# Zeros of the second key and value buffers by transfer, and a new order of the steps

### What does this kernel compute?

```python
scale = t_emb @ w_scale
offset = t_emb @ w_offset
h = layer_norm(x) * scale + offset
q = h @ wq / jnp.sqrt(jnp.asarray(d, h.dtype))
q = q.reshape(b, l, NH, KD).transpose(0, 2, 1, 3)
k = (h @ wk).reshape(b, l, NH, KD).transpose(0, 2, 1, 3)
v = (h @ wv).reshape(b, l, NH, KD).transpose(0, 2, 1, 3)
q = rotary_pos_emb(q)
k = rotary_pos_emb(k)
logits = jnp.einsum('bhik,bhjk->bhij', q, k)
a = jax.nn.softmax(logits, axis=-1)
y = jnp.einsum('bhij,bhjv->bhiv', a, v)
y = y.transpose(0, 2, 1, 3).reshape(b, l, d)
x = x + y @ wo
h2 = layer_norm(x, mlp_ln_scale)
h2 = jax.nn.gelu(h2 @ w1) @ w2
return x + h2
```

### What was edited?

Until now the zeros of the second buffers (`k_spread[1]`, two halves, and `v_diag[1]`) were written by GpSimd and VectorE. They are now copied from a new array of zeros in DRAM by three transfers on the SyncE queue, behind the loads of `x` for steps 0 to 3 and ahead of `wo`, `w1`, `w2` and the loads of steps 4 to 7. VectorE now writes both halves of `k_spread[0]`. ScalarE's sums of the first residual give the negative mean, and GpSimd's normalising adds it where it subtracted the mean. The lists of all five engines are reordered, and some pieces move between engines: the rotation of the queries of step 0's first half and of step 7's, and the normalising of step 7's first half, from VectorE to GpSimd; the offsets of step 6 and of step 7's first half from GpSimd to VectorE; the last eviction of the normed residual from VectorE to ScalarE. The number of matmuls that only keep TensorE busy goes from 20 to 19.

```diff
-ZEROED = (1, 1)
+ZEROED = (1, LANDED)
...
             load_x(2)
             load_x(3)
+            for g in range(K_SLOTS // SLOTS):
+                sp.dma_start(k_spread[1][:, SLOTS * g:SLOTS * (g + 1), :],
+                             zeros[:, 0:SLOTS * ST_TOKENS].rearrange("p (j c) -> p j c", j=SLOTS)).then_inc(s_kzero[1][g], LANDED)
+            sp.dma_start(v_diag[1][:, :, :, :, :].rearrange("p t b h c -> p (t b h c)"), zeros).then_inc(s_vzero[1], LANDED)
             sp.dma_start(wo_sb[:, :], wo).then_inc(s_wo_w, LANDED)
...
             set_constants()
             set_warm()
-            zero_k_dve(1, 1)
+            zero_k_dve(0, 0)
             x_statistics(0, 0, 2)
             x_aggregate(0, 0, 2)
+            zero_k_dve(0, 1)
             x_statistics(0, 2, 4)
-            zero_k_dve(0, 0)
             x_aggregate(0, 2, 4)
...
             rotate_dve(0, 1, 2, 4)
-            rotate_dve(0, 0, 0, 2)
             modulate(2)
+            cosine_products(1, 0)
             swap_partners(1, 0)
-            cosine_products(1, 0)
             shift(0, 0)
...
-                    last = nc.gpsimd.tensor_scalar(xn2[:, t, :], x1_sb[:, ST * m + t, :], mean_of_residual(m, t),
-                                                   rstd[:, t:t + 1], ALU.subtract, ALU.mult)
+                    last = nc.gpsimd.tensor_scalar(xn2[:, t, :], x1_sb[:, ST * m + t, :], minus_mean(m, t),
+                                                   rstd[:, t:t + 1], ALU.add, ALU.mult)
...
             pool.wait_ge(s_const, 2)
-            zero_k_pool(0, 1)
-            zero_k_pool(1, 0)
             x_inv_sigma(0, 0, 2)
...
             normalise_pool(2)
-            zero_v(1)
+            rotate(0, 0, 0, 2)
             rotate(0, 0, 2, 4)
```

More of the change, by code:

```diff
@@ L47, in build @@
 def build(nc, x, cond, w_scale, w_offset, wqk, wv, wo, ln_scale, w1, w2, rope, identity,
+          zeros,
           out):
@@ L92, in build @@
         square_x = sb("square_x", [P, TILES, DIM])
-        mean_1 = sb("mean_1", [P, TILES])
+        negm_1 = sb("negm_1", [P, TILES])
         sumsq_1 = sb("sumsq_1", [P, TILES])
@@ L100, in build @@
         stats = sb("stats", [P, ST, 6])
+        negm = sb("negm", [P, ST])
         mv = sb("mv", [P, ST, 2])
@@ L228, in aggregated, with minus_mean @@
             return ST * sum(n not in XB for n in range(m)) + (hi if m >= 0 and m not in XB else 0)
-        def mean_of_residual(m, t):
+        def minus_mean(m, t):
             if m in XB:
-                return mean_1[:, ST * m + t:ST * m + t + 1]
-            return mv[:, t, 0:1]
+                return negm_1[:, ST * m + t:ST * m + t + 1]
+            return negm[:, t:t + 1]
         def mlp_taken(m, hi=ST):
@@ L311, in _ @@
             place_v(1)
+            place_k(2, 0)
             place_k(2, 1)
-            place_k(2, 0)
             place_v(2)
-            place_v(3)
             place_k(3, 0)
             place_k(3, 1)
+            place_v(3)
+            place_v(4)
             place_k(4, 1)
-            store(0, 0, 2)
-            store(0, 2, 4)
-            place_v(4)
             place_v(5)
@@ L324, in _ @@
             place_k(5, 0)
+            store(0, 0, 2)
+            place_k(6, 1)
             place_k(6, 0)
-            place_k(6, 1)
+            store(0, 2, 4)
+            store(1)
             place_v(6)
+            place_k(7, 1, 0, 2)
             place_k(7, 0, 0, 2)
-            place_k(7, 1, 0, 2)
             place_k(7, 1, 2, 4)
@@ L333, in _ @@
             place_v(7, 2, 4)
-            for m in range(1, 7):
+            for m in range(2, 7):
                 store(m)
@@ L482, in normalise_dve @@
                 last.then_inc(s_xn, hi - lo)
[L484 to L488, removed]
             def add_offset_dve(m, lo=0, hi=ST):
@@ L548, in _ @@
             rotate_dve(0, 1, 2, 4)
-            rotate_dve(0, 0, 0, 2)
             modulate(2)
+            cosine_products(1, 0)
             swap_partners(1, 0)
-            cosine_products(1, 0)
             shift(0, 0)
+            cosine_products(1, 1)
             swap_partners(1, 1)
-            cosine_products(1, 1)
             transpose_exp(0, 0)
@@ L566, in _ @@
             shift(1, 0)
+            swap_partners(2, 0)
             cosine_products(2, 0)
-            swap_partners(2, 0)
             shift(1, 1)
             transpose_y(0, 2, 4)
+            swap_partners(2, 1)
             cosine_products(2, 1)
-            swap_partners(2, 1)
             transpose_exp(1, 1)
@@ L578, in _ @@
             norm_statistics(0, 2, 4)
+            norm_aggregate(0, 2, 4)
             modulate(4)
-            norm_aggregate(0, 2, 4)
             transpose_y(1)
+            cosine_products(3, 0)
             swap_partners(3, 0)
-            cosine_products(3, 0)
             swap_partners(3, 1)
@@ L591, in _ @@
             transpose_exp(2, 0)
+            divide(2, 1)
             modulate(5)
-            divide(2, 1)
             divide(2, 0)
@@ L600, in _ @@
             transpose_y(2)
+            swap_partners(4, 1)
             mlp_residual(0, 2, 4)
-            swap_partners(4, 1)
             transpose_exp(3, 0)
@@ L605, in _ @@
             transpose_exp(3, 1)
-            modulate(6)
             divide(3, 0)
@@ L611, in _ @@
             cosine_products(5, 0)
+            modulate(6)
             swap_partners(5, 0)
             shift(4, 0)
+            swap_partners(5, 1)
             cosine_products(5, 1)
             transpose_exp(4, 1)
-            normalise_dve(7, 0, 2)
-            swap_partners(5, 1)
+            add_offset_dve(6)
             residual(3)
@@ L624, in _ @@
             modulate(7, 2, 4)
+            add_offset_dve(7, 0, 2)
+            swap_partners(6, 0)
             cosine_products(6, 0)
-            swap_partners(6, 0)
             residual(4)
@@ L630, in _ @@
             swap_partners(6, 1)
+            cosine_products(6, 1)
             transpose_exp(5, 0)
-            cosine_products(6, 1)
             transpose_exp(5, 1)
@@ L638, in _ @@
             swap_partners(7, 0)
+            cosine_products(7, 1)
             swap_partners(7, 1)
-            cosine_products(7, 1)
-            rotate_dve(7, 0, 0, 2)
             residual(5)
@@ L657, in _ @@
             norm_statistics(7, 0, 2)
+            transpose_exp(7, 1)
             norm_aggregate(7, 0, 2)
-            transpose_exp(7, 1)
             divide(7, 1)
@@ L664, in _ @@
             norm_aggregate(7, 2, 4)
-            evict_nT_dve(7, 2, 4)
             mlp_residual(7, 0, 2)
@@ L672, in zero_v @@
                 nc.gpsimd.memset(v_diag[u][:, :, :, :, :], 0.0).then_inc(s_vzero[u], 1)
-            def zero_k_pool(u, g):
-                nc.gpsimd.memset(k_spread[u][:, SLOTS * g:SLOTS * (g + 1), :], 0.0).then_inc(s_kzero[u][g], 1)
             def normalise_pool(m, lo=0, hi=ST):
@@ L734, in mlp_inv_sigma_sums @@
                 after(pool, b_n, done(m - 1, hi))
-                nc.gpsimd.tensor_tensor(msq_1[:, lo:hi], mean_1[:, k], mean_1[:, k], ALU.mult).then_inc(b_moments, hi - lo)
+                nc.gpsimd.tensor_tensor(msq_1[:, lo:hi], negm_1[:, k], negm_1[:, k], ALU.mult).then_inc(b_moments, hi - lo)
                 nc.gpsimd.tensor_scalar(sqeps_1[:, lo:hi], sumsq_1[:, k], 1.0 / DIM, EPS, ALU.mult,
@@ L778, in mlp_inv_sigma @@
                                         ALU.add).then_inc(b_veps, hi - lo)
+                nc.gpsimd.tensor_scalar(negm[:, lo:hi].unsqueeze(2), mv[:, lo:hi, 0:1], -1.0, 0.0, ALU.mult, ALU.add)
                 pool.wait_ge(b_veps, done(m, hi))
@@ L802, in _ @@
             normalise_pool(2)
-            zero_v(1)
+            rotate(0, 0, 0, 2)
             rotate(0, 0, 2, 4)
+            pool.wait_ge(s_mod, 2)
+            add_offset(2)
             x_inv_sigma_sums(3)
@@ L815, in _ @@
             rotate(2, 1)
+            add_offset(3)
             x_inv_sigma_sums(5)
@@ L820, in _ @@
             rotate(3, 1)
-            x_inv_sigma_sums(6)
             add_offset(4)
             rotate(3, 0)
+            x_inv_sigma_sums(6)
             normalise_pool(6)
@@ L826, in _ @@
             mlp_normalise(1)
+            add_offset(5)
             rotate(4, 1)
-            add_offset(5)
             rotate(4, 0)
             x_inv_sigma_sums(7, 0, 2)
-            add_offset(6)
+            normalise_pool(7, 0, 2)
             mlp_inv_sigma_sums(2)
@@ L836, in _ @@
             normalise_pool(7, 2, 4)
+            mlp_residual_pool(1)
             rotate(5, 0)
@@ L839, in _ @@
             mlp_normalise(3)
-            add_offset(7, 0, 2)
-            mlp_residual_pool(1)
             rotate(6, 1)
+            mlp_inv_sigma_sums(4)
             add_offset(7, 2, 4)
-            mlp_inv_sigma_sums(4)
+            mlp_residual_pool(2)
             mlp_normalise(4)
@@ L847, in _ @@
             rotate(7, 1, 0, 2)
+            rotate(7, 1, 2, 4)
+            rotate(7, 0, 0, 2)
             rotate(7, 0, 2, 4)
-            mlp_residual_pool(2)
-            rotate(7, 1, 2, 4)
```

(143 more changed lines are left out.)

4 lines of the change are left out of this document (removed).

### What did one profiled run look like?

One profiled execution on the slowest core, in us unless ns is written; L12 is line 12 of the kernel. 1 busy time (PEld: TensorE's weight loads), 2 busy tenths in 40 slices (PEclk: granted clock), 3 DMA queues, 4 the chain that ended last, 5 costly groups with the idle time before them and its releaser, 6 DMA issues. The chain is left out here.

```text
span 155.2 us, 5747 instructions
## 1 busy us (share of the span) xinstructions
PE 138.7 (89%) x2148; PEld 101.3 (65%) x2148; DVE 121.2 (78%) x210; ACT 109.0 (70%) x327; POOL 117.3 (76%) x182
## 2 busy tenths in 40 slices
PE   6787898797988869999999999969996999999992
PEld 5655466635646665767585768566854886958992
DVE  6779899999999799999998779956999775344021
ACT  4992624996982999449889939954498848984530
POOL 8978989989859898968798799895689107861910
PEclk9999999999999999999999999999999999999999
DMA  4996112310114210024311100122001126011231
GB/s 133 267 276 169 46 47 71 101 26 0 42 48 112 54 44 4 0 70 111 81 38 30 47 4 0 36 57 57 17 25 29 37 76 177 0 37 39 70 101 36
DMA packets 17788, 10.14 MB, mean 65 GB/s; under 512 B 2528, under 2 KB 16864, under 8 KB 17760
## 3 DMA queue, kind: packets, MB, share of 16 engines
q1 hardware_dynamic: 16816, 9.18, 21.9%
q10 hardware_dynamic: 944, 0.59, 1.4%
HBM read 3.21 MB, written 2.10 MB: 34 GB/s over the span
## 5 line engine op out<-in xcount | busy, mean ns | idle before, releaser
L1169 PE MATMUL bank_o<-w_sb,gelu 128*128 128x128 f32 x256 | 33.4, 278 | 0.0
L1169 PEld LDWEIGHTS bank_o<-w_sb,gelu 128*128 128x128 f32 x256 | 31.0, 191 | 3.7 <-issue 3.2
L1159 PE MATMUL bank_s<-nT,w1s_sb 128*128 128x512 f32 (+1 forms) x80 | 31.7, 515 | 0.8 <-ACT nT L944 0.8
L950 ACT ACTIVATE gelu<-bank_s 128x512 f32<-128x512 f32 (+1 forms) x40 | 19.2, 511 | 8.4 <-PE bank_s L1159 6.6
L938 ACT ACTIVATE expd<-shifted 128x1024 f32<-128x1024 f32 x16 | 16.9, 1056 | 8.9 <-DVE shifted L420 8.9
L427 DVE STREAM_TRANSPOSE eT<-expd 128x1024 f32<-128x1024 f32 x16 | 19.6, 1232 | 2.1 <-ACT expd L938 2.1
L759 POOL TENSOR_TENSOR sin_qk<-swap_qk,rope_sb 128x512 f32<-128x512 f32 (+1 forms) x16 | 18.2, 1139 | 4.0 <-issue 3.0
L417 DVE TENSOR_REDUCE neg_max<-bank_s 128x32 f32<-128x1024 f32 x16 | 19.4, 1213 | 1.9 <-PE bank_s L1121 1.6
L420 DVE TENSOR_TENSOR shifted<-bank_s,neg_max 128x1024 f32<-128x1024 f32 x16 | 19.6, 1225 | 1.5
L787 POOL TENSOR_SCALAR xn<-x_sb,mean,rstd 128x128 f32<-128x128 f32 x24 | 18.8, 796 | 0.6
L1159 PEld LDWEIGHTS bank_s<-nT,w1s_sb 128*128 128x128 f32 x80 | 13.5, 190 | 7.6 <-issue 7.0
(11 more groups left out here) (88 smaller groups left out, 277.4 us busy)
## 6 DMA issues: line engine op xcount, KB each, us to landing
x_sb<-x_in SPq DMA_DIRECT2D x7, 256.0 KB, 5.4
v_diag<-v_pad SPq DMA_DIRECT2D x24, 72.0 KB, 2.1
block_out<-x_sb SPq DMA_DIRECT2D x6, 256.0 KB, 2.4
k_spread<-kT SPq DMA_DIRECT2D x40, 32.0 KB, 1.9
v_diag<-v_pad SPq DMA_DIRECT2D x16, 36.0 KB, 2.4
w_sb<-w_in SPq DMA_DIRECT2D x2, 256.0 KB, 4.3
block_out<-x_sb SPq DMA_DIRECT2D x4, 128.0 KB, 1.9
k_spread<-kT SPq DMA_DIRECT2D x24, 16.0 KB, 1.8
```

Of the source, the lines that this page charges most:

```text
L950: nc.scalar.activation(gelu[m % 2][:, c, cols(lo, hi)], bank_s[:, c, cols(lo, hi)], ACT.Gelu_apprx_tanh).then_inc(b_g, hi - lo)
L1159: nc.tensor.matmul(bank_s[:, c, cols(lo, hi)], w1s_sb[:, P * c:P * (c + 1)], nT[:, cols(lo, hi)], start=True, stop=True).then_inc(b_h, hi ...
L1169: last = nc.tensor.matmul(bank_o[:, DIM * t:DIM * (t + 1)], gelu[m % 2][:, c, P * t:P * (t + 1)], w2_sb[:, c, :], start=(c == 0 and t == l ...
```

### How long did it take before?

| | before |
|---|---|
| time, median of 3 runs | 157.17 us |
| profiled execution, its own time | 157.05 us |
| span of its profile | 155.2 us |
| TensorE matmul busy | 138.7 us (89%) |
| VectorE busy | 121.2 us (78%) |
| GpSimd busy | 117.3 us (76%) |
| ScalarE busy | 109.0 us (70%) |
| granted TensorE clock | 1.00 |
| bytes moved by all transfers | 10.14 MB |

### What was expected?

It took the transfers to bound the first 25 us, with the zeros delaying the first keys and logits: 157.2 + 6 for the delay - 1.9 for the reorder = 161.3 us, range 156.0 to 164.5.

### Did it help?

The edit cost 3.4% of the run time.

The kernel after takes 162.73 us (median of 4 runs, 161.53 to 163.86) beside 157.34 us before (4 runs, 157.1 to 157.6): a ratio of 1.0338, interval 1.0281 to 1.0396. It is slower by about 5.4 us. For three kernels further down (zeros by memsets again, zeros on GpSimd's queue, zeros later in SyncE's list), executions more than 1.5% above the fastest are left out of the ratio, so it is not the quotient of the medians, and the profiles of the first and the third are of such executions.

What follows compares the result with a forecast made beforehand.

Steps and rivals of the forecast that it cites:

- the start of the logits: First 25 us: first keys land at about 24 to 26 us, first logits start 5 to 8 us later than before, 6 as middle.
- the delay would not be given back: After the start: VectorE, 96% busy between 30 and 40 us, has no slack, and later TensorE runs full.
- How the keys came to wait: SyncE's queue at the start: keys issued at 13.08 us wait behind 3.28 MB of zeros.
- The bandwidth: Transfers at the start: 3.28 MB of zeros take 11.7 us at 280 GB/s, 10 us at 326 GB/s.
- The rival of the forecast: Start: long rows run much faster, or keys overtake zeros; first logits on time, 155.5 us; chance of faster 0.25.
- the sum: Whole kernel: 157.2 + 6 - 1.9 = 161.3 us, the adding of the negative mean at nothing.
- The memsets: GpSimd's start: 3.55 and 2.01 us removed, little on the path; first statistics ready about 0.3 us after its memsets end.
- Adding the negative mean costs nothing: GpSimd's normalising of the residual: adding the negative mean instead of subtracting the mean changes the time by nothing.
- The gain of 1.9 us from the new order: Reordered engine lists: recover 1.5 to 2 us where TensorE waited for GpSimd and VectorE; 1.9 us in the sum.

### Why was the prediction right, and where it was not?

The forecast was slower, 161.3 us within 156.0 to 164.5; measured were 162.73 us.

**Main cause.** 3.28 MB of zeros were put ahead of the first keys in the transfers, and the first logits came 6.7 us late (25.15 against 18.47 us), VectorE's first maximum 7.5 us. With these transfers alone the kernel before went from 157.42 to 164.69 us; with memsets in their place the changed kernel took 157.4 us; with the zeros of the keys moved behind the first keys and those of the values behind the first values 158.83 us. The forecast had 5 to 8 us for the start of the logits, 6 as a middle. That the delay would not be given back, because VectorE is full from 30 us and TensorE later, is what the trace shows as far as step 5: 7.5 us at step 0, 7.3 us at step 5.

**How the keys came to wait** was only partly as forecast. I had them issued at 13.08 us and waiting behind the zeros. In fact SyncE itself was held: it took 9.80 us to issue four loads, one of them 5.81 us, and reached the keys at 20.06 us; these landed in 2.3 us. Why an issue is held was not measured. The Trainium skill, in "DMA: Bandwidth & Descriptors", section "Queues, rings and completion order", says that each DMA engine consumes descriptors in ring order; the 9.8 us of a transfer of half a kilobyte behind the zeros agrees. Nor is the one queue the whole story: with the zeros issued by GpSimd on its own queue, the first four keys were issued from 12.96 us, took 9.8 us to land instead of 1.9 us, and the first logits started at 24.88 us, nearly as late; the kernel took 160.86 us. There the zeros slowed, from another queue, the loads ahead of the keys (the last took 15.0 us to land instead of 6.0 us) and the keys. Whether they do so in the transfer engines or in the memory behind them, and how much of these 160.86 us is GpSimd's time for issuing, was not separated.

**The bandwidth** was taken as 280 to 326 GB/s; the zeros ran in microseconds of up to 437 GB/s, and the busy stretch grew by about 9 us, not 10 to 11.7. The rival of the forecast, that long rows run much faster, was true in part and did not save the start: the keys were issued only at 20.06 us, and the first logits started at 25.15 us, inside the 24 to 26 us that were forecast for their landing. What the sum left out is the clock: TensorE stood still for 6 us, its granted clock was 0.50, its lower level, while the first logits ran, and they took 0.87 us longer.

**The memsets** saved on GpSimd were rightly given nothing at the start, though by a wrong reading: VectorE's statistics were ready at 4.20 us, 0.3 us before GpSimd's memsets ended at 4.49 us and not after. GpSimd's work on them started at 4.54 us before and at 4.47 us after.

**"Adding the negative mean costs nothing"** was the step that failed in kind: a term put at nothing. It was worth 4.0 us: alone in the kernel before it brought 157.42 to 153.42 us, because GpSimd's operation fell from 796 to 448 ns, 32 times, and the normalising of the residual was on the chain before TensorE's last stretch. The trace of before had both figures, 796 ns for subtract and multiply and 499 ns on average for add and multiply on the same shape; I did not compare them.

**The gain of 1.9 us from the new order** was mis-attributed. Measured is a loss: with the same zeros and mean the old order took 160.81 us and the new 162.73 us; with memsets and the negative mean, the new order took 0.9954 of the kernel before and the old 0.9734. This second pair holds more than the order, because GpSimd then has the memsets beside the work that the new order gave it, and in that trace TensorE waits 2.36 us for it early. One piece of the loss is seen, a wait of 1.5 us for the last step's values that the old order does not have; the rest was not traced to single moves.

So the sum came out near partly by luck. The zeros cost 7.3 us in the old order where I had 6, and about 6 us in the new one (1.0338 against 0.9954 with memsets), so the parts have no one price. Mean and new order together changed the time from 164.69 us (zeros alone) to 162.73 us, by -2.0 us where I had -1.9, but as -4.0 and +1.9 and not as 0 and -1.9.

### What carries over to other kernels?

Memsets moved to the transfer engines are not free where transfers bound the start: count the bytes that stand ahead of the first transfer that something waits for, in whatever queue they run, and put bulk that is wanted later behind it. A sum of engine time saved (12.5 us of GpSimd here) tells nothing until the row of the wait is found that it ends. When a change has several parts, compare the mean duration of each rewritten operation with its nearest relative in the same trace, and time the parts alone: here one part was worth more than 2.5% and was hidden by the others.

### What did the hardware show that was not expected?

- GpSimd's operation with two per-partition scalars on 128x128 floats takes 796 ns as subtract and multiply and 448 to 451 ns as add and multiply.
- An issue of a load of `x` on SyncE, 0.43 to 0.53 us for eight of nine before and 1.87 us for the ninth, took 5.81 us while 3.28 MB of zeros stood ahead in its queue, and held everything behind it in SyncE's list.
- A 16 KB key on ScalarE's queue, in which no zeros stood, took 5.2 us to land instead of 1.9 us while the zeros ran on SyncE's queue.
- Transfers of zeros in rows of 8 and 9 KB from DRAM, together with the loads, reached 437 GB/s in one microsecond; the loads alone had reached 326 GB/s in the kernel before.
